# Output stage in one bank per group, parts of the preparation on ScalarE and GpSimd, one-hot places as outer products, and earlier priming

## The chip, the cores and the metric

One core of a Trainium2 chip runs the whole program in one launch. The metric is the device time in microseconds, taken over three runs. The core's engines are TensorE (PE, with its weight loads as PEld), VectorE (DVE), ScalarE (ACT), GpSimd (POOL) and SyncE, which issues DMAs.

## What is computed

The input X is 64 sequences of 64 tokens with 128 features, 4096 tokens in all. Four blocks follow each other, each on normalised rows and most of them added back to X:

```
1  step(h, x): aw = softmax([x,h] W_attn^T + b);  comb = relu([x, aw enc] W_comb^T + b)
               h = tanh(comb W_ih^T + h W_hh^T + b);  out = h W_out^T + b_out, and out = 0 after a stop
2  mixture of 16 experts on 8 rows of 512 tokens: top 2 by softmax; position = cumulative count;
   buf[e, pos] = x (dropped from position cap on); silu(buf Wg) * (buf Wfc) Wproj; y = sum_k p_k out[e_k, pos_k]
3  slot attention, 3 rounds: q = ln(slots) Wq; attn = softmax(k q) + 1e-8, divided by its sum; update; MLP
4  mixture of 8 experts over all tokens, top 2, weights cw (zero for the others): sum_e cw_e (silu(x Wg) * (x Wu)) Wd
```

## The kernel before

X lies in SBUF as 32 tiles of 128 tokens (`NT`), worked in 8 groups (`NG`) of 4 (`TPG`), 512 columns each, which is one bank of PSUM in float32. There is no scheduler: each engine has its own program, written by hand, and engines meet by semaphores alone. `after(eng, name, k)` waits until the count `name` has reached k + 3, where `prime` has put in the first two, so it is a buffer handed back; `phase_end` makes all four engines wait for each other. `in_order((f, lag), ...)` runs f for group step - lag at each step. `own` is an engine's wait for its own earlier writes.

In order of time, with the ends of the phases as the trace has them:

- Preparation, to 55.5 us. X is normalised on VectorE (`stats`, `normalise`; `root` is its square root on ScalarE) and transposed (`turn_x`, kept as f16 high part by ScalarE's `keep_x`, with `low_x` as the rest). W_comb's scale is bounded by magnitudes (`absx`, `mB`, `ctxmax`), and `fold` multiplies weights and contexts (8 times four products of 128x128, L1662, and a bias, L1667). `XL` takes the tokens' part of the scores (L1688). The routers' matrices of block 2 are folded through W_out (`WoX`).
- The scan of block 1, 64 steps in two halves, to 420.3 us.
- Output stage, phase 3, to 464.9 us. `hidden_out` on TensorE makes h W_out^T and, in 16 more columns, what the router of block 2 takes from it; `add_output` on VectorE adds it to X and takes the rows' mean and variance; `first_logits` on GpSimd takes the reciprocal root (`ln_rstd`) and puts the router's logits together; ScalarE copies logits out of PSUM (L819, L820) and normalises rows (`scale_rows`, L828).
- Routing, phase 4: the top two experts of each token, their counts, and the slot (`sd` with drops, `sc` without) as numbers.
- Dispatch, phase 5, 482.9 to 502.7: VectorE turns the numbers into one-hot matrices of 128 tokens by 128 slots (`places`, L607 and L612), TensorE multiplies them with the rows (L1046), ScalarE copies (L870).
- Experts of block 2, phase 6, to 536.5; the first three groups' collection weights are made here on VectorE (`ahead`).
- Collection to 563.6: weights (L661, L662, L664) turned by TensorE (L1088), products, added to X (L668). GpSimd stages outputs (L499) and then begins on the slots (`condition`, L508).
- Slot attention of block 3 as one sequence of 8 groups times three rounds (`attn`, L727), to 856.4.
- Routing of block 4 on VectorE (`route`, L549 to L560, then to L777), to 864.4, then its experts: TensorE products L1208 in units of two halves, ScalarE's SiLU (`ffn_silu`), VectorE's product (`prod`, L803) and sum (`y_added`, L791).

## Time and profile before

| | us |
|---|---|
| median of 3 runs | 1162.68 (1162.34 to 1164.60) |
| profiled execution | 1161.85, its span 1160.1 |
| TensorE busy, share of span | 956.2, 82% |
| VectorE | 774.4, 67% |
| ScalarE | 566.4, 49% |
| GpSimd | 504.9, 44% |

A stage is read by itself: its engine with the least idle time sets its length. Granted clock is that of TensorE as a share of 2.4 GHz; 0.50 is 1.2 GHz. A row of the timeline gives start, duration, engine, line of the program, operation, output and inputs with their shape; the number behind x counts instructions, and a float32 product of TensorE appears as two of them.

### The profile page before, as it was taken

To read this page: it belongs to the slowest core of one execution; us is meant where nothing else is said; L and a number is where in the kernel's file an instruction comes from. 1 tells how busy PE (TensorE), PEld (TensorE's weight loads), DVE (VectorE), ACT (ScalarE), POOL (GpSimd) and SP (SyncE) were. 2 spreads that over 40 slices of the span, in tenths; PEclk is the share of its full clock that TensorE was granted. 3 is DMA by queue.
4 is the path that set the end of the run, shared out by engine and by line. 5 is a ranking of instruction groups with operands and counts; after the bars stand their busy time and mean duration, and the time that the engine had idled before them with its cause. 6 is when DMAs were issued, how large, how long until landed. Compare 5 with 4: busy or idle time off the path is not lost.

```text
span 1160.1 us, 33506 instructions
## 1 busy us (share of the span) xinstructions
PE 956.2 (82%) x10789; PEld 754.2 (65%) x10789; DVE 774.4 (67%) x3165; ACT 566.4 (49%) x1787; POOL 504.9 (44%) x1033
## 2 busy tenths in 40 slices
PE   2899999999999997677817667567569999999998
PEld 1777777777777775424605445454458888888887
DVE  7755555565555544887799989899945555555555
ACT  2444444444444434256568888788652222222222
POOL 3198777777775315022385665847940000000000
PEclk9955555555555555698968878878659999999999
DMA  5000000000000010204000000000000000000000
GB/s 190 1 1 0 0 0 0 0 0 0 0 0 0 0 55 1 73 1 181 2 1 2 1 1 2 1 2 1 1 1 2 9 9 9 9 0 9 9 9 9
DMA packets 3880, 17.17 MB, mean 15 GB/s; under 512 B 1008, under 2 KB 1136, under 8 KB 3056
## 3 DMA queue, kind: packets, MB, share of 16 engines
q1 hardware_dynamic: 3824, 16.52, 3.7%
q8 instruction: 23, 0.38, 0.1%
q14 instruction: 33, 0.27, 0.1%
HBM read 14.42 MB, written 2.10 MB: 14 GB/s over the span
## 4 chain that ended last, share of the span: by engine, by line
PE 30%; DVE 16%; POOL 7%; issue 3%; ACT 3%; ACTq 0%; DVEq 0%; POOLq 0%; PEldq 0%
PE bank L1208 15%; PE bank L1201 10%; DVE bn L453 3%; DVE R L739 2%; POOL rs L466 2%; POOL rs L517 1%; DVE mv L457 1%; DVE ring L727 1%; POOL ring L526 1%; DVE ring L612 1%; DVE R L746 1%; POOL nm L464 1%; POOL ve L465 1%; DVE attn_top L716 1%; PE bank L1062 1%
## 5 line engine op out<-in xcount | busy, mean ns | idle before, releaser
L984 ACT ACTIVATE ring<-bank 128x512 f32<-128x512 f32 x128 | 76.5, 598 | 217.0 <-PE bank L1208 210.5
L1208 PE MATMUL bank<-zT_high_,weights_halves 128*128 x512 | 165.6, 405 | 6.5 <-DVEq L320 3.3
L803 DVE TENSOR_TENSOR ring<-ring,bank 128x512 f32<-128x512 f32 x128 | 88.1, 688 | 68.3 <-PE bank L1208 47.5
L1712 PEld LDWEIGHTS bank<-awb,W1B 128*128 128x128 f16 x4096 | 119.0, 104 | 22.2 <-issue 21.5
L1712 PE MATMUL bank<-awb,W1B 128*128 128x4 f16 x4096 | 129.6, 167 | 0.4 <-DVE awb L1543 0.4
L1201 PEld LDWEIGHTS bank<-W1B,ring 128*128 128x128 f32 x1024 | 123.1, 192 | 4.6
L1201 PE MATMUL bank<-W1B,ring 128*128 128x128 f32 x1024 | 123.4, 275 | 0.0
L791 DVE SCALAR_TENSOR_TENSOR X<-bank,R,X 128x128 f32 x256 | 72.1, 345 | 65.0 <-PE bank L1201 65.0
L1208 PEld LDWEIGHTS bank<-zT_high_,weights_halves 128*128 128x128 f32 x512 | 93.1, 191 | 24.0 <-issue 7.2
L1208 PE MATMUL bank<-zT_low,weights_halves 128*128 x256 | 101.0, 394 | 0.0
L1635 ACT ACTIVATE h<-bank,b_h 128x32 f32<-128x32 f32 x128 | 36.7, 287 | 111.3 <-PE bank L1730 111.3
L1549 DVE TENSOR_REDUCE nmax<-bank 32x1 f32<-32x64 f32 x128 | 27.2, 212 | 71.9 <-PE bank L1736 71.9
L517 POOL TENSOR_TENSOR rs<-ve,mhalf 128x4 f32<-128x4 f32 x64 | 72.1, 1127 | 5.3
L1172 PE MATMUL bank<-wsq,ring 128*128 128x128 f32 x192 | 34.2, 332 | 43.6 <-ACT ring L955 43.6
L1722 PE MATMUL bank<-odd_even,weight 32*64 32x32 f32 x512 | 54.0, 292 | 19.1 <-ACT weight L1631 2.0
L1128 PE MATMUL bank<-ident,ring 128*128 128x128 f32 x224 | 45.6, 340 | 27.1 <-ACT ring L932 24.6
L1128 PEld LDWEIGHTS bank<-ident,ring 128*128 128x128 f32 x224 | 33.5, 176 | 46.9 <-ACT ring L932 26.4
L1722 PEld LDWEIGHTS bank<-odd_even,weight 32*64 32x64 f32 x512 | 40.6, 199 | 35.8 <-issue 34.0
L932 ACT ACTIVATE ring<-R,rs 128x128 f32<-128x128 f32 x192 | 61.3, 402 | 2.5 <-POOL rs L517 2.4
L453 DVE BATCH_NORM_STATS2 bn<-R 128x6 f32<-128x128 f32 x288 | 61.9, 278 | 0.8
L1172 PEld LDWEIGHTS bank<-wsq,ring 128*128 128x128 f32 x192 | 28.8, 230 | 49.2 <-ACT ring L955 48.7
L1628 ACT ACTIVATE bank<-bank,nmax 32x64 f32<-32x64 f32 x128 | 34.3, 268 | 48.5 <-DVE nmax L1549 48.5
(395 smaller groups left out, 2307.2 us busy)
## 6 DMA issues: line engine op xcount, KB each, us to landing
X<-x_dram SPq DMA_DIRECT2D x4, 512.0 KB, 5.7
R<-ctxT_dram SPq DMA_DIRECT2D x1, 2048.0 KB, 12.5
R<-ctx_tok_dram SPq DMA_DIRECT2D x1, 2048.0 KB, 7.7
R<-condb_dram SPq DMA_DIRECT2D x1, 2048.0 KB, 7.9
W1B<-wgu_dram SPq DMA_DIRECT2D x1, 2048.0 KB, 13.2
out_dram<-X SPq DMA_DIRECT2D x8, 256.0 KB, 2.0
W1B<-wgf_dram SPq DMA_DIRECT2D x1, 1024.0 KB, 4.6
W1B<-wdn_dram SPq DMA_DIRECT2D x1, 1024.0 KB, 15.2
```

The source lines that it names most:

```text
L453: own.do(dve.bn_stats(bn6[w][u][:, q], one(src, n * TPG + q)))
L517: root = pool.tensor_tensor(rs[0][u][:], ve[0][u][:], mhalf[:], ALU.pow)
L791: own.do(stt(one(X, j), bank[6 + e % 2][:, q * C:(q + 1) * C], one(cw, j)[:, e:e + 1], one(X, j), ALU.mult, ALU.add))
L803: tt(ring[2 + f][e % 2][:], ring[f][e % 2][:], bank[2 + f][:], ALU.mult).then_inc(S("prod"), 1)
L932: last = act.activation(dst, src, ACT.Copy, scale=rs[0][u][:, q:q + 1])
L984: act.activation(ring[f][e % 2][:], bank[f][:], ACT.Silu).then_inc(S("ffn_silu"), 1)
L1128: last = pe.transpose(bank[u][:, q * C:(q + 1) * C], src, ident[:])
L1172: last = mm(bank[4 + u][:, q * C:(q + 1) * C], ring[2][u][:, q * C:(q + 1) * C], W["w2"], start=True, stop=True)
L1201: last = mm(bank[6 + e % 2][:, q * C:(q + 1) * C], ring[2 + f][e % 2][:, q * C:(q + 1) * C], wdn[:, e * FC + f, :], start=(f == 0), stop=( ...
L1208: last = mm(ps, wgu2[w_][:, e, at:at + P], zT2[z_][:, ds(n * 512, 512)], start=(i == 0), stop=(i == 2))
L1712: last = mm(psC[g][:, 4 * p:4 * p + 4], EWp[i][:, g * (BG // 2) + p, :], awb[g][:, 2 * p:2 * p + 2, :].rearrange("p b k -> p (b k)"), star ...
L1722: last = mm(psT[b][i * NS:(i + 1) * NS], weight[b][:], odd_even[:, i], start=True, stop=True)
```

## The change

Eight edits, with what each does:

- Preparation. `ctxmax`, VectorE's maximum over magnitudes, becomes two sums of magnitudes on ScalarE (`sum_ctx`), each over half of the context. `low_x` goes from VectorE to GpSimd. The routers' transposes and folds go, on TensorE, from inside the loop over `XL` to ahead of the first `fold`, with their copies on ScalarE between `keep_x(4)` and `keep_x(5)`.
- Output stage. TensorE runs two loops: one with only the wide products, each group in its own bank and without waits, and one with the routers' small products, into the same bank once VectorE has taken the output out (`output_added`). GpSimd takes its reciprocal root first and waits for logits behind it.
- Routing and dispatch. Positions become one-hot rows of 8 slots (`place`, and `kept` with drops); the 128 places of a tile are the outer product of 16 experts and 8 slots (`crossed`), the second choice's on GpSimd.
- Experts and collection. The same outer product replaces the comparisons; the weights m1, m2 are multiplied into the one-hot experts first. GpSimd's `V` and `condition` wait for the last group's weights to be turned.
- Slot attention. Four scalings per group become one and an addition.
- Last experts. `y_added`, `prod` and `ffn_silu` are primed ahead of the routing.

TensorE at the start of the output stage, before (one group is two such threes; two groups shown):

```order
L1753 MATMUL bank<-tok,tri 128x32
L999 MATMUL bank<-ring,R 64x16 x4
L1001 MATMUL bank<-bout,ones 128x288
L1004 MATMUL bank<-ring,R 128x144 x2
L999 MATMUL bank<-ring,R 64x16 x4
L1001 MATMUL bank<-bout,ones 128x288
L1004 MATMUL bank<-ring,R 128x144 x2
```

and the change, from the sixth group's wide products to the second group's small ones:

```order
L996 MATMUL bank<-bout,ones 128x512
L999 MATMUL bank<-wsq,R 128x128 x4
L996 MATMUL bank<-bout,ones 128x512
L999 MATMUL bank<-wsq,R 128x128 x4
L1007 MATMUL bank<-ring,R 64x16 x8
L1008 MATMUL bank<-bout,ones 128x64
L1011 MATMUL bank<-ring,R 128x16 x4
L1007 MATMUL bank<-ring,R 64x16 x8
L1008 MATMUL bank<-bout,ones 128x64
```

The small products with bias now stand behind all eight wide groups rather than ahead of each half.

VectorE in dispatch, before:

```order
L607 TENSOR_SCALAR ring<-iota,rt 128x128 x4
L612 SCALAR_TENSOR_TENSOR ring<-iota,rt,ring 128x128 x4
L607 TENSOR_SCALAR ring<-iota,rt 128x128 x4
L612 SCALAR_TENSOR_TENSOR ring<-iota,rt,ring 128x128 x4
L607 TENSOR_SCALAR ring<-iota,rt 128x128 x4
```

and the change, the first of these the product of first choices of groups 0 and 1:

```order
L306 TENSOR_TENSOR ring<-R 128x512 x2
L623 TENSOR_TENSOR ring<-ring 128x512
L306 TENSOR_TENSOR ring<-R 128x512
L623 TENSOR_TENSOR ring<-ring 128x512
L306 TENSOR_TENSOR ring<-R 128x512
```

with GpSimd's program at the same place, where before nothing stood:

```order
L490 TENSOR_TENSOR R<-R 128x64
L492 TENSOR_TENSOR R<-R,rs 128x64
L306 TENSOR_TENSOR ring<-R 128x512 x8
L504 TENSOR_SCALAR sdx<-mvx 128x4
```

Per group eight operations of VectorE become two, and one of GpSimd joins them. The diff, cut to its core:

```diff
-        (m1, m2, i1, i2, sd1, sd2, sc1, sc2, ra, rb, rc, rd) = (rt[:, i, :] for i in range(12))
+        (m1, m2, i1, i2, ra, rb, rc, rd) = (rt[:, i, :] for i in range(8))
+        place1, place2, kept1, kept2 = (R7[:, 5 * NT * E0 + i * NT * CAP:5 * NT * E0 + (i + 1) * NT * CAP]
+                                        .rearrange("p (j s) -> p j s", s=CAP) for i in range(4))
...
+        def crossed(eng, to, picked, places, n):
+            js = slice(n * TPG, (n + 1) * TPG)
+            four = [P, TPG, E0, CAP]
+            return eng.tensor_tensor(to.rearrange("p (q e s) -> p q e s", q=TPG, e=E0),
+                                     picked[:, js].unsqueeze(3).to_broadcast(four),
+                                     places[:, js].unsqueeze(2).to_broadcast(four), ALU.mult)
         COUNTED = {"NAMF": ("z_stats", "z_rstd", "z_z"), "KAMF": ("z_turned", "z_zT"),
...
-                pool.wait_ge(S("logits_kept"), 2 + n + 1)
+                ln_rstd(pool, own, "a", 0, n, n, u)
+                pool.wait_ge(S("logits_kept"), n + 1)
                 own.do(pool.tensor_tensor(l_h[:, js], l_h[:, js], bc(keep[:, js], E0), ALU.mult))
                 own(pool.tensor_tensor(l_x[:, js], l_x[:, js], bc(sdx[:, js], E0), ALU.mult))
                 own(pool.tensor_tensor(l_h[:, js], l_h[:, js], l_x[:, js], ALU.add))
-                ln_rstd(pool, own, "a", 0, n, n, u)
...
+            for n in range(NG):
+                after(pool, "places", n - 2)
+                crossed(pool, ring[2][n % 2][:], oh2, kept2, n).then_inc(S("second_places"), 1)
...
-            after(pool, "weights_turned", AHEAD - 1)
+            after(pool, "weights_turned", NG - 1)
...
-                after(dve, "y", n)
-                after(dve, "logits_kept", n)
+                dve.wait_ge(S("y"), n + 1)
                 for q in range(TPG):
                     j = n * TPG + q
-                    own.do(stt(one(X, j), bank[2 * u + q // 2][:, q % 2 * EX:q % 2 * EX + C], keep[:, ds(j, 1)], one(X, j),
+                    own.do(stt(one(X, j), bank[n][:, q * C:(q + 1) * C], keep[:, ds(j, 1)], one(X, j),
                                ALU.mult, ALU.add))
                 own.sync_apart()
+                dve.nop().then_inc(S("output_added"), 1)
                 ln_stats(dve, own, "a", 0, n, n, u, X)
...
-            for k, (oh, i, sd, sc) in enumerate(((oh1, i1, sd1, sc1), (oh2, i2, sd2, sc2))):
+            iota8 = iota[:, 0:CAP].unsqueeze(1).to_broadcast([P, NT, CAP])
+            for k, (oh, place, kept) in enumerate(((oh1, place1, kept1), (oh2, place2, kept2))):
...
-                own(stt(sc, i, float(CAP), rc, ALU.mult, ALU.add))
-                own(tsc(sc, sc, 100.0 * CAP, None, ALU.add))
-                own(stt(sd, sc, 1.0, rb, ALU.add, ALU.mult))
-                own(tsc(sd, sd, -1.0, None, ALU.add))
+                own(tt(place, iota8, bc(rc, CAP), ALU.is_equal))
+                own.do(tt(kept, place, bc(rb, CAP), ALU.mult))
...
+            def first_places(n, u):
+                after(dve, "places", n - 2)
+                own.do(crossed(dve, ring[0][u][:], oh1, kept1, n))
...
-                for q in range(TPG):
-                    j = n * TPG + q
-                    own.do(tsc(ring[2][u][:, q * C:(q + 1) * C], iota[:], sd1[:, ds(j, 1)], None, ALU.is_equal))
+                dve.wait_ge(S("second_places"), n + 1)
                 own.sync()
-                for q in range(TPG):
-                    j = n * TPG + q
-                    cs = slice(q * C, (q + 1) * C)
-                    last = stt(ring[1][u][:, cs], iota[:], sd2[:, ds(j, 1)], ring[2][u][:, cs], ALU.is_equal, ALU.add)
-                last.then_inc(S("places"), 1)
-            in_order((places, 0))
+                tt(ring[1][u][:], ring[0][u][:], ring[2][u][:], ALU.add).then_inc(S("places"), 1)
+            in_order((first_places, 0), (places, 1))
             phase_end(dve, 5)
+            def weights_of(n, to, other):
+                own.do(crossed(dve, to, oh1, place1, n))
+                own(crossed(dve, other, oh2, place2, n))
+                return tt(to, to, other, ALU.add)
...
+            own.do(tt(oh1, oh1, bc(m1, E0), ALU.mult))
+            own.do(tt(oh2, oh2, bc(m2, E0), ALU.mult))
...
+                if p % 2 and p // 2 < AHEAD:
+                    weights_of(p // 2, ahead[p // 2], ring[2][0][:])
...
-                    own.do(tsc(ring[0][u][:, cs], iota[:], sc1[:, ds(j, 1)], m1[:, ds(j, 1)], ALU.is_equal, ALU.mult))
-                    own.do(tsc(ring[1][u][:, cs], iota[:], sc2[:, ds(j, 1)], m2[:, ds(j, 1)], ALU.is_equal, ALU.mult))
-                own.sync()
-                tt(ring[0][u][:], ring[0][u][:], ring[1][u][:], ALU.add).then_inc(S("weights"), 1)
+                weights_of(n, ring[0][u][:], ring[1][u][:]).then_inc(S("weights"), 1)
...
-                for q in range(TPG):
-                    cs = slice(q * NS, (q + 1) * NS)
-                    last = tsc(ring[4][u][:, cs], ring[4][u][:, cs], tb4[u][:, q:q + 1], EPS_ATTN,
-                               ALU.mult, ALU.add)
-                last.then_inc(S("attn"), 1)
+                e4 = ring[4][u][:, 0:TPG * NS]
+                own(tt(e4.rearrange("p (q s) -> p q s", s=NS), e4.rearrange("p (q s) -> p q s", s=NS), bc(tb4[u][:], NS),
+                       ALU.mult))
+                tsc(e4, e4, EPS_ATTN, None, ALU.add).then_inc(S("attn"), 1)
...
+            prime(dve, "y_added")
+            prime(dve, "prod", lead=2 * FC)
             after(dve, "f_logits_kept", NG - 1)
             route(dve, own, E1, 2)
...
+                act.wait_ge(S("first_router"), n + 1)
+                js = slice(n * TPG, (n + 1) * TPG)
+                for i, to in enumerate((l_h, l_x)):
+                    last = act.activation(to[:, js].rearrange("p j e -> p (j e)"), bank[n][:, i * TPG * E0:(i + 1) * TPG * E0],
                                           ACT.Copy)
                 last.then_inc(S("logits_kept"), 1)
...
-            in_order((keep_logits_parts, 0), (scale_rows, 1))
+            in_order((keep_logits_parts, 0), (scale_rows, 0))
...
+            prime(act, "ffn_silu")
             act.wait_ge(S("route_shifted"), 2)
...
-            def hidden_out(n, u):
-                after(pe, "a_stats", n - 2)
-                after(pe, "logits_kept", n - 2)
-                for i in range(2):
-                    ps, j = bank[2 * u + i], n * TPG + 2 * i
-                    for b in range(4):
-                        q, r = b // 2, b % 2
-                        mm(ps[r * NS:(r + 1) * NS, 2 * EX + q * E0:2 * EX + (q + 1) * E0], xhT[:, :, 2 * j + b], wr0c,
-                           start=True, stop=True)
-                    mm(ps[:, 0:2 * EX], ones3[:], bout3[0:3].unsqueeze(1).to_broadcast([3, 2, EX]), start=True,
-                       stop=False, skip_group_check=True)
-                    for q in range(2):
-                        last = mm(ps[:, q * EX:(q + 1) * EX], HT[:, 2 * (j + q):2 * (j + q) + 2, :].rearrange("p b t -> p (b t)"),
-                                  WoX, start=False, stop=True, skip_group_check=True)
+            def hidden(j):
+                return HT[:, 2 * j:2 * j + 2, :].rearrange("p b t -> p (b t)")
+            for n in range(NG):
+                mm(bank[n][:], ones3[:], bout3[0:3, 0:C].unsqueeze(1).to_broadcast([3, TPG, C]), start=True, stop=False,
+                   skip_group_check=True)
+                for q in range(TPG):
+                    last = mm(bank[n][:, q * C:(q + 1) * C], hidden(n * TPG + q), W["WoT"], start=False, stop=True,
+                              skip_group_check=True)
                 last.then_inc(S("y"), 1)
-            in_order((hidden_out, 0))
+            for n in range(NG):
+                pe.wait_ge(S("output_added"), n + 1)
+                ps_h, ps_x = (bank[n][:, i * TPG * E0:(i + 1) * TPG * E0] for i in range(2))
+                for b in range(2 * TPG):
+                    q, r = b // 2, b % 2
+                    mm(ps_x[r * NS:(r + 1) * NS, q * E0:(q + 1) * E0], xhT[:, :, n * 8 + b], wr0c, start=True, stop=True)
+                mm(ps_h, ones3[:], bout3[0:3, C:EX].unsqueeze(1).to_broadcast([3, TPG, E0]), start=True, stop=False,
+                   skip_group_check=True)
+                for q in range(TPG):
+                    last = mm(ps_h[:, q * E0:(q + 1) * E0], hidden(n * TPG + q), Wo_router, start=False, stop=True,
+                              skip_group_check=True)
+                last.then_inc(S("first_router"), 1)
...
+            def low_x(n):
+                pool.wait_ge(S("xh_kept"), n + 1)
+                hi, lo = (xh16[:, :, n * 8:(n + 1) * 8, k] for k in range(2))
+                own.do(pool.tensor_tensor(lo, xhT[:, :, n * 8:(n + 1) * 8], hi, ALU.subtract))
...
             for name, scaled in (("WhhT", 0), ("WihT", 4)):
                 if scaled:
+                    for n in range(5):
+                        low_x(n)
                     pool.wait_ge(S("dve_prepared"), scaled)
...
+            for n in range(5, NG):
+                low_x(n)
+            own.sync()
...
-            dve.wait_ge(s_ctx, 16)
-            own(dve.tensor_reduce(ctxmax[:], ctxT, AX_X, ALU.max, apply_absolute_value=True))
-            tsc(mB, mB, ctxmax[:], None, ALU.mult).then_inc(S("dve_prepared"), 1)
+            dve.wait_ge(S("ctx_summed"), 2)
+            tsc(mB, mB, ctx_sum[:, 0:1], ctx_sum[:, 1:2], ALU.mult, ALU.add).then_inc(S("dve_prepared"), 1)
...
-            low_x(0)
-            low_x(1)
...
                 ew_low(n)
-                if n + 2 < NG:
-                    low_x(n + 2)
...
+            act.wait_ge(s_ctx, 16)
+            def sum_ctx(i):
+                half_ = slice(i * NT * C // 2, (i + 1) * NT * C // 2)
+                act.activation(W1B[:, half_], ctxT[:, half_], ACT.Abs, accum_out=ctx_sum[:, i:i + 1])\
+                    .then_inc(S("ctx_summed"), 1)
+            keep_x(1)
+            sum_ctx(0)
             root(2)
-            for n in range(1, 4):
-                keep_x(n)
+            keep_x(2)
+            sum_ctx(1)
+            keep_x(3)
             root(3)
             keep_x(4)
+            act.wait_ge(S("router_turned"), 1)
+            act.activation(ring[3][0][:, 0:2 * C + E0], bank[6][:, 0:2 * C + E0], ACT.Copy)\
+                .then_inc(S("router_turned_kept"), 1)
+            act.activation(b_outX[:, 0:C], ROW["b_out"], ACT.Copy)
+            act.wait_ge(S("router_folded"), 1)
+            act.activation(Wo_router, bank[5][:, 0:E0], ACT.Copy)
+            act.activation(b_outX[:, C:EX], bank[5][:, E0:2 * E0], ACT.Copy).then_inc(S("router_folded_kept"), 1)
...
+            pe.wait_ge(S("centre"), 1)
+            pe.transpose(bank[6][:, 0:C], W["WoT"], ident[:])
+            pe.transpose(bank[6][:, C:2 * C], ROW["b_out"], ident[:])
+            mm(bank[6][:, 2 * C:2 * C + E0], centre[:], wr0[:], start=True, stop=True).then_inc(S("router_turned"), 1)
+            pe.wait_ge(S("router_turned_kept"), 1)
+            for k, rows_ in enumerate((Wo_rows, b_out_col)):
+                last = mm(bank[5][:, k * E0:(k + 1) * E0], rows_, wr0c, start=True, stop=True)
+            last.then_inc(S("router_folded"), 1)
             pe.wait_ge(S("dve_prepared"), 3)
             for n in range(NG):
+                if n == 1:
+                    pe.wait_ge(S("router_folded_kept"), 1)
                 fold(n)
                 if n == 0:
...
-                if n == 1:
-                    pe.wait_ge(S("centre"), 1)
-                    pe.wait_ge(S("ew_taken"), 6)
-                    pe.transpose(bank[6][:, 0:C], W["WoT"], ident[:])
-                    pe.transpose(bank[6][:, C:2 * C], ROW["b_out"], ident[:])
-                    mm(bank[6][:, 2 * C:2 * C + E0], centre[:], wr0[:], start=True, stop=True)\
-                        .then_inc(S("router_turned"), 1)
-                if n == 5:
-                    pe.wait_ge(S("ew_taken"), 7)
-                    pe.wait_ge(S("router_turned_kept"), 1)
-                    for k, rows_ in enumerate((Wo_rows, b_out_col)):
-                        last = mm(bank[4][:, k * E0:(k + 1) * E0], rows_, wr0c, start=True, stop=True)
-                    last.then_inc(S("router_folded"), 1)
```

## Rows read from the trace of the kernel before

**Rows 1.** Windows by stage: length, each engine's busy time, TensorE's granted clock, DMA

```profile
core 0: us, PE busy (x) PEld busy (x) DVE busy (x) ACT busy (x) POOL busy (x), PEclk, DMA share, GB/s
...
420.30:464.90 44.60, 36.95 (x209) 27.91 (x209) 19.09 (x97) 17.60 (x67) 22.52 (x64) 0.50 0.10 36
...
482.90:502.70 19.80, 11.17 (x128) 9.54 (x128) 15.58 (x64) 9.96 (x17) 0.00 (x0) 0.83 0.00 1
...
563.60:856.40 292.80, 182.85 (x1408) 138.22 (x1408) 257.83 (x1201) 225.98 (x668) 201.80 (x295) 0.79 0.00 1
...
864.40:1160.10 295.70, 291.83 (x1789) 259.65 (x1789) 160.19 (x384) 76.52 (x128) 0.00 (x0) 0.99 0.02 7
```

**Rows 2.** Timeline, preparation, VectorE and ScalarE: start, us, line, idle before

```profile
21.99 4.42 DVE L1489 TENSOR_REDUCE ctxmax<-R 128x1 f32<-128x4096 f32 x1
...
20.62 0.63 ACT L1584 ACTIVATE R<-bank 128x512 f32<-128x512 f32 x1
29.20 0.21 ACT L1596 ACTIVATE sdx<-sdx 128x8 f32<-128x8 f32 x1 [7.96 <-DVE sdx L1451]
```

**Rows 3.** Timeline, preparation, TensorE: the folds and a routers' fold

```profile
31.37 2.08 PE L1662 MATMUL bank<-wsq,R 128*128 128x128 f32 x8 [2.94 <-DVE wsq L1498]
...
36.71 1.06 PE L1662 MATMUL bank<-wsq,R 128*128 128x128 f32 x8
...
41.21 1.16 PE L1662 MATMUL bank<-wsq,R 128*128 128x128 f32 x8
...
42.62 1.16 PE L1662 MATMUL bank<-wsq,R 128*128 128x128 f32 x8
...
51.81 0.62 PE L1702 MATMUL bank<-ring 128*128 128x16 f32 x4
```

**Rows 4.** Timeline, collection, VectorE and GpSimd at once

```profile
547.83 0.33 DVE L661 TENSOR_SCALAR ring<-iota,rt 128x128 f32<-128x128 f32 x1
...
549.48 1.13 DVE L664 TENSOR_TENSOR ring<-ring 128x512 f32<-128x512 f32 x1
...
554.76 0.69 DVE L664 TENSOR_TENSOR ring<-ring 128x512 f32<-128x512 f32 x1
...
549.45 0.61 POOL L499 COPY ring<-R 128x512 f32 x1 [1.88 <-PE bank L1096]
...
553.12 1.26 POOL L508 TENSOR_TENSOR R<-R,rows 128x512 f32<-128x512 f32 x1
```

**Rows 5.** Timeline, output stage, TensorE: two halves of a group begin

```profile
427.23 0.76 PE L999 MATMUL bank<-ring,R 128*64 128x16 f32 x8
...
429.53 0.77 PE L999 MATMUL bank<-ring,R 128*64 128x16 f32 x8
```

**Rows 6.** Timeline, output stage, GpSimd: first and last of a group's eight operations

```profile
428.25 0.22 POOL L464 TENSOR_SCALAR nm<-mv 128x4 f32<-128x4 f32 x1 [1.73 <-DVE mv L457]
...
431.13 0.32 POOL L479 TENSOR_TENSOR R<-R 128x64 f32<-128x64 f32 x1
```

**Rows 7.** Timeline, routing of block 4, VectorE: the last of it

```profile
863.72 0.42 DVE L777 TENSOR_TENSOR R<-R 128x256 f32<-128x256 f32 x1
```

**Rows 8.** Timeline, dispatch, VectorE: two groups' first operations

```profile
487.20 0.88 DVE L607 TENSOR_SCALAR ring<-iota,rt 128x128 f32<-128x128 f32 x4 [0.22 <-PE bank L1046]
...
489.17 0.88 DVE L607 TENSOR_SCALAR ring<-iota,rt 128x128 f32<-128x128 f32 x4
```

**Rows 9.** Waits, 538 to 564, TensorE: total, times, longest

```profile
PE bank L1088 <- DVE ring L664: 3.5, 3, 2.3
```

**Rows 10.** Timeline, slot attention, VectorE: one group's scalings

```profile
622.60 0.74 DVE L727 TENSOR_SCALAR ring<-ring,attn_inv 128x64 f32<-128x64 f32 x4
```

**Rows 11.** Timeline, start of the last experts, TensorE

```profile
859.51 1.22 PE L1208 MATMUL bank<-zT_high_,weights_halves 128*128 x2 [3.16 <-ACTq L320]
...
864.47 1.19 PE L1208 MATMUL bank<-zT_high_,weights_halves 128*128 x2 [3.31 <-DVEq L320]
...
869.19 0.62 PE L1208 MATMUL bank<-zT_high_,weights_halves 128*128 x2
```

43 lines of the change are left out of this document (5 added, 38 removed).

## The prediction

> **What bounds the kernel now.** I read the busy shares by stage first, then in each stage that the change touches the timeline of the engine that is full there, then the waits. [rows 1] is the table by stage: no engine is full over the whole program, so each stage needs a sum of its own. In the output stage (420.3 to 464.9) TensorE is busy 36.95 of 44.6 us at a granted clock of 0.50, that is 1.2 GHz; the missing 7.65 us are its last wait, after its work is done. In dispatch (482.9 to 502.7) VectorE has 15.58 of 19.8 us and GpSimd nothing. In the slot-attention stage, 292.8 us, VectorE (257.8) and ScalarE (226.0) are both near full. In the last 296 us TensorE is busy 291.8 at a clock of 0.99; nothing the change does can shorten that stretch, only its start. The scan (55.5 to 420.3) is untouched. So the change is a matter of the stages' edges, and of five stages of 8 groups each.
>
> All sums go against the profiled execution: 1161.85 us, span 1160.1. The median of the runs is 1162.68, 0.83 more; I carry the difference over unchanged.
>
> **Preparation.** VectorE loses one reduction of 128x4096, 4.42 us [rows 2], which stands in the chain weights, fold scale, first fold: the first fold waits 2.94 us for VectorE's `wsq` [rows 3]. In its place ScalarE sums magnitudes twice over 128x2048. By the 128x512 activation at 0.63 us [rows 2], a quarter of the size, that is an estimated 2 us each; ScalarE is idle for 8 us just there [rows 2], but the root of the statistics of the third piece now stands behind them, some 2 us later, and the normalisation of tiles stands behind that. Of 4.4 us I keep 1.5 to 3. The eight `low_x` subtractions leave VectorE and go to GpSimd, where the nearest row, a 128x512 operation on two inputs, took 1.26 us [rows 4]; five of them now stand ahead of GpSimd's own split of WihT. Against that stands a lock that [rows 4] shows: the VectorE add of 128x512 (L664) takes 0.69 us alone, but 1.13 when a GpSimd copy of 0.61 us runs from the same moment. What VectorE and GpSimd do at once from SBUF is so paid one after the other. Four of the eight subtractions fall beside VectorE's work on the critical chain and may cost it up to 1 us each. The routers' matmuls leave the loop of context products, where TensorE has no gap: two of its products (the trace lists each float product twice, so x4) took 0.62 us there [rows 3], with two transposes and one more about 1 us. They now stand ahead of the first fold, where TensorE waits anyway. Sum: 1.5 to 3 gained on the reduction, 1 on the routers, 1 to 3 paid for root and lock. I take -1.5, with -3.6 and +0.5 as ends.
>
> **Output stage.** Before, TensorE's period is 2.30 us for half a group, two tiles: 4 small products (L999), the bias (L1001), two of 128x144 (L1004); one half begins at 427.23, the next at 429.53 [rows 5]. Sixteen halves are 36.9 us, and the engines behind add the rest. The clock stays at 0.50 though TensorE has no gap.
>
> After, a first loop makes only the wide products, 8 groups of one bias of 128x512 and four 128x128. The folds of the preparation have this very shape: at 1.2 GHz the four took 2.08 us, at 36.71 1.06, and from 41.21 on, with the clock at 2.4 GHz, a whole group takes 1.41 (41.21 to 42.62) [rows 3]. So two groups of about 2.15 and one between, then five of 1.41, less the overlap of the last: 12.3 us. The first routers' group (8 of 64x16, a bias, 4 of 128x16) then ends 1.75 later, by half of [rows 5]'s 1.5 for the 8 and twice 0.62 for the four, less overlap, and its two copies 0.5 after that: t0 + 14.6. From there GpSimd sets the pace, since it now has logits for 8 groups one after the other: the eight operations of a group, reciprocal root and four products on logits, run from 428.25 to 431.45, 3.2 end to end [rows 6]. Before, it idled 1.73 us ahead of such a group for VectorE's `mv` [rows 6]. 14.6 + 7 x 3.2 = 37.0, and 2.6 for the last scaling of rows and copies: 39.6. TensorE's routers' groups hardly limit this even at 1.2 GHz: the 8 small ones take 1.5 (two times 0.76 [rows 5]), the bias some 0.4 (what 2.30 leaves beside them), the four narrow ones 1.2 to 2.08 (by 31.37 [rows 3], eight times as wide), 3.1 to 4.0, and I take 3.5. Before 44.57: gain 4.9. Its lower end: if the clock stays at 1.2 GHz, the first loop is 8 x 2.15 = 17.2 and routers' groups of 3.5 are 28, 45.2 + 2 = 47.2 in all: +2.7.
>
> **Routing.** Per choice four operations of 128x32 go and two of 128x256 come; operations of this size take 0.42 us [rows 7], the small ones 0.18: 0. The table turns from numbers to one-hot places.
>
> **Dispatch.** Before, VectorE is the pace: per group four comparisons (L607, 0.88 us) and four compare-and-add (L612) of 128x128, and one group begins at 487.20, the next at 489.17: 1.96 [rows 8]. After, VectorE has two operations of 128x512 per group (0.6 net each, by L664 [rows 4]) and GpSimd the third (1.26 at the end, some 1.1 net by L508 [rows 4]). If the two engines ran freely, the pace would be TensorE's (1.4 us per group, 11.17 / 8 [rows 1]): -3.9. But [rows 4] says they exclude each other: 0.6 + 0.6 + 1.1 = 2.3 to 2.4 per group, 0.45 more than 1.96, over 7.5 groups +3.5. I take +3.5, since the rows show the very pair of engines with the very size.
>
> The Trainium skill ("SBUF — State Buffer", the rule on the port pair that VectorE and GpSimd share) states the same as a rule: the pair is held exclusively by one of them for a whole instruction, and a VectorE operation with two SBUF inputs is among those that need it. By that rule the dispatch loses 3.5 us, as the rows say; without it it would gain 3.9. It speaks against this edit and against `low_x`.
>
> **Experts and collection.** Experts: two operations of 128x512 more at the start (+0.4, they also shift the stage's first waits), per odd p three of 128x512 instead of 9 over two p: 0, bounds +-1, from their difference in price. Collection: the weights are three operations of 128x512 (1.95) instead of 8 small and one (from 547.83 to 550.61 in [rows 4], 0.4 of it the lock's); TensorE's waits for them, 3.5 us in 3 waits [rows 9], vanish. GpSimd's L508 now starts only after the last weights are turned, which takes its collision away; what hangs on it, the slots' noise, is wanted well after. I take -3.4 (-3.8 to -2).
>
> **Slot attention.** 24 times four scalings of 128x64 (0.74 us for the four, some 0.65 until the next operation may start [rows 10]) become one of 128x256 (0.42 [rows 7], 0.45 with its handoff) and a plain one of 128x256, 0.2: no change. The new operation has two SBUF inputs, where the old took its factor as a scalar, so it can be held up by GpSimd, by 0.44 us as L664 was [rows 4], but VectorE is not alone in being full: 0, bounds +-1.5.
>
> **The start of the last stage.** Before, the priming of `ffn_silu`, `prod` and `y_added` stands behind the routing on each engine, so TensorE waits 3.16 us for ScalarE's count and, after one unit of 1.9 us, 3.31 us for VectorE's [rows 11], which has its last routing operation at 863.72 [rows 7]. After, both stand ahead. TensorE starts at about 856.5 and runs four units of about 1.9 at 1.2 GHz until bank and buffer must be given back: VectorE's first product can come at 864.1 at the earliest. The sixth unit, before at 869.19 [rows 11], then begins at 864.95. Gain 4.2; lower end 2.2, if VectorE or the clock holds it a second time.
>
> **Sum.** -1.5 - 4.9 + 0 + 3.5 + 0 - 3.4 + 0 - 4.2 = -10.5: 1151.4 for the profiled execution and 1152.2 as the median. The terms' ends (2 here, 1.5 there), not all on one side, give 1148.5 to 1156.
>
> **Rivals.**
> - *The ports do not exclude.* The products with a repeated operand read only 128x32 and 128x8 elements, so GpSimd may leave room for VectorE; against it, L499, a copy with one input, held it up too. Dispatch -3.9 rather than +3.5, preparation 2 better: 1142.8. Chance 0.14.
> - *The clock stays at 1.2 GHz in the output stage.* Before, it did over 44 us with TensorE busy throughout [rows 1, 5]; for the rise speaks only that the same wide shape raised it in the folds [rows 3]. The output stage is then +2.7 rather than -4.9: 1159.8 (1163.8 with routers' groups of 4.0). Chance 0.14.
> - *Slower: GpSimd's product with both operands repeated.* No row has such an access; if it costs 3.0 us rather than 1.26, GpSimd sets dispatch at 3.0 a group, and with the lock VectorE's 1.2 come on top: 4.2 instead of 2.4, over 7.5 groups 13.5 more than forecast, so 1165.7. It ends above before from 2.6 us per product (10.5 / 7.5 = 1.4 more than 1.2). GpSimd's rows of this size (0.61 to 1.26 [rows 4]) speak against it. Chance 0.06.
>
> **How the numbers follow.** Forecast 0.66. The likeliest is 1152.2. The first rival alone lies below 1146 and the third above 1160; the range 1146 to 1160 takes in the forecast with its ends and the second rival, and leaves out the 0.20 of the others. A measurement of this kernel tells 0.2% from no change, 2.3 us: below 1160.4 is faster. Faster has the forecast, the first rival and most of the second: 0.89; same takes a piece of the second and of the forecast's tail: 0.07; slower the third and no more: 0.04, as part of it only reaches no change.
>
> **What the profile after would show.** Output stage: granted clock 1.0 after its first groups, 12 to 13 us until the first small products, and GpSimd without gaps at 3.2 us a group. Dispatch: GpSimd's 8 products 1.2 us each and VectorE's of 128x512 lengthened to 1.1 or more beside them. Collection: no wait of TensorE for weights. The last stage: first product right behind the routers' copy and no wait for ScalarE's or VectorE's sequencer. The forecast is wrong if the clock of the output stage reads 0.50 throughout, if VectorE's products in dispatch stay at 0.69, or if slot attention's length moves by more than 1.5 us, since that stage is a third of the time and I priced it at nothing.

## The result

The changed kernel took 1158.03 us in the median (1155.93 to 1161.16, 8 runs) against 1164.60 (1162.34 to 1166.65, 8 runs) for the kernel before, run beside it. The ratio is 0.9942, interval 0.9927 to 0.9957, so 6.7 us less. I had predicted 1152.2 with a range of 1146 to 1160. The sign and the range held. Of the 10.5 us that the sum promised, 6.7 came, or 5.9 in the two profiled executions (1161.85 and 1155.93), and the terms did not come as the sum had them.

The table by stage of the changed kernel, to be read beside [rows 1]. Columns are the stretch, its length, busy time of TensorE, its weight loads, VectorE, ScalarE and GpSimd, then TensorE's granted clock:

```profile
core 0: us, PE busy (x) PEld busy (x) DVE busy (x) ACT busy (x) POOL busy (x), PEclk, DMA share, GB/s
...
419.74:461.87 42.13, 37.88 (x272) 33.47 (x272) 18.44 (x97) 16.71 (x53) 22.49 (x64) 0.66 0.11 39
...
479.50:502.77 23.27, 13.32 (x128) 11.70 (x128) 16.31 (x17) 9.96 (x17) 12.47 (x8) 0.71 0.00 1
...
535.63:560.03 24.40, 21.70 (x224) 19.06 (x225) 16.52 (x24) 18.70 (x33) 6.89 (x10) 0.89 0.55 217
560.03:853.70 293.67, 184.94 (x1408) 138.50 (x1408) 257.73 (x1151) 225.84 (x668) 204.78 (x295) 0.78 0.00 1
```

The output stage's clock is 0.66 rather than 0.50, and dispatch now has GpSimd in it for 12.5 us. The lengths of all stages, each from the end of the last instruction of one phase to that of the next:

| stage | before | changed | difference | predicted |
|---|---|---|---|---|
| preparation | 54.44 | 54.20 | -0.2 | -1.5 |
| scan | 365.22 | 365.54 | +0.3 | 0 |
| output stage | 45.16 | 42.13 | -3.0 | -4.9 |
| routing | 17.84 | 17.64 | -0.2 | 0 |
| dispatch | 20.05 | 23.27 | +3.2 | +3.5 |
| experts of block 2 | 33.10 | 32.86 | -0.2 | 0 |
| collection | 27.85 | 24.40 | -3.5 | -3.4 |
| slot attention | 292.69 | 293.67 | +1.0 | 0 |
| from there to the 21st product of the last experts' first stage (seventh unit) | 13.97 | 10.64 | -3.3 | -4.2 |
| the rest | 287.31 | 287.36 | 0 | 0 |

**Output stage.** TensorE's timeline, with [rows 3, 5] for before:

```profile
420.61 2.08 PE L999 MATMUL bank<-wsq,R 128*128 128x128 f32 x8
...
425.39 1.16 PE L999 MATMUL bank<-wsq,R 128*128 128x128 f32 x8
...
433.51 1.34 PE L1007 MATMUL bank<-ring,R 128*64 128x16 f32 x16
...
434.91 1.06 PE L1011 MATMUL bank<-ring,R 128*128 128x16 f32 x8
...
439.74 1.89 PE L1011 MATMUL bank<-ring,R 128*128 128x16 f32 x8
```

The wide products went to 2.4 GHz from the third group on, as forecast. The first small ones began at 433.51, 13.4 us after the stage's first product, where I had 12.3. They took 1.34 + 1.06 = 2.4 us, where I had 1.75, and from 439.74 on the clock was back at 1.2 GHz, 3.26 us a group. GpSimd's timeline, with [rows 6]:

```profile
436.43 0.29 POOL L488 TENSOR_TENSOR R<-R,tok 128x64 f32<-128x64 f32 x1 [9.06 <-ACT R L822]
...
459.45 0.29 POOL L488 TENSOR_TENSOR R<-R,tok 128x64 f32<-128x64 f32 x1
```

It waits 9.06 us for the first logits and then takes 23.0 us for seven groups, 3.29 each without a gap. In this profile the mechanism is the predicted one, begun 1.7 us later and 0.09 a group slower.

**Dispatch.** VectorE (first three lines) and GpSimd, one group:

```profile
482.11 1.34 DVE L623 TENSOR_TENSOR ring<-ring 128x512 f32<-128x512 f32 x1
483.49 0.69 DVE L306 TENSOR_TENSOR ring<-R 128x512 f32<-128x512 f32 x1
484.32 1.34 DVE L623 TENSOR_TENSOR ring<-ring 128x512 f32<-128x512 f32 x1
...
483.54 1.57 POOL L306 TENSOR_TENSOR ring<-R 128x512 f32<-128x512 f32 x1 [0.63 <-DVE ring L623]
```

The period is 2.21 us (482.11 to 484.32) against 1.96 [rows 8]. GpSimd's product ends at 485.11, and VectorE's sum, issued at 484.32, ends at 485.66: it does its 0.55 us of work only once GpSimd is done.

The stage's +3.2 us is not all of this kind. VectorE's last sum ends 17.76 us after the stage's start, where its last operation ended after 16.40 before: 1.4 us later. The other 1.9 lie behind it, 5.51 instead of 3.65 us, and most of them are TensorE's. Its last two groups took 1.81 us each, where the three ahead of them and the last one of before took 1.16:

```profile
494.51 1.16 PE L1052 MATMUL bank<-ring,R 64*128 64x128 f32 x16 [1.04 <-DVE ring L623]
496.71 3.62 PE L1052 MATMUL bank<-ring,R 64*128 64x128 f32 x32 [1.04 <-DVE ring L623]
...
499.12 1.16 PE L1046 MATMUL bank<-ring,R 64*128 64x128 f32 x16 [0.80 <-DVE ring L612]
```

The last line is the kernel before. The granted clock was 0.75 behind the last sum, 1.00 before. In the second profiles of both kernels VectorE's part is the same to 0.2 us (17.76 and 16.56), and the part behind it is 5.51 and 4.55.

**Collection.** Of TensorE's waits for VectorE's weights [rows 9] none is left. Its longest wait there is for nothing that the profile shows, at the phase's start:

```profile
PE bank L1094 <- issue: 2.2, 1, 2.2
```

**Start of the last experts.** With [rows 7, 11]:

```profile
854.70 1.21 PE L1214 MATMUL bank<-zT_high_,weights_halves 128*128 x2 [1.00 <-issue]
...
863.11 0.70 PE L1214 MATMUL bank<-zT_high_,weights_halves 128*128 x2 [2.97 <-DVE ring L807]
...
862.27 1.29 DVE L807 TENSOR_TENSOR ring<-ring,bank 128x512 f32<-128x512 f32 x2 [0.57 <-DVE R L783]
```

TensorE starts 1.0 us after the routers' product, runs five units and waits 2.97 us for VectorE's first product, which comes right behind its routing.

### The profile page after: what moved, and what is told of

It is laid out like the page before. It is cut to its first block, busy times and chain, and to the rows that moved or that the text cites. A ratio compares the mean times of both kernels' runs of the same rounds, so it can differ in the third digit from the quotient of the medians.

```text
span 1154.2 us, 33485 instructions
## 1 busy us (share of the span) xinstructions
PE 962.4 (83%) x10853; PEld 763.4 (66%) x10853; DVE 760.3 (66%) x3010; ACT 568.9 (49%) x1774; POOL 531.9 (46%) x1049
## 4 chain that ended last, share of the span: by engine, by line
PE 51%; DVE 20%; ACT 11%; POOL 9%; issue 7%; DMA 1%; ACTq 0%; SPq 0%; DVEq 0%; POOLq 0%
PE bank L1214 15%; PE bank L1207 10%; PE bank L1748 5%; PE bank L1734 5%; ACT bank L1643 4%; PE bank L1746 4%; ACT weight L1646 3%; DVE bn L463 3%; DVE nmax L1556 2%; POOL rs L476 2%; PE bank L1739 2%; DVE R L743 2%; DVE rsum L1539 2%; POOL rs L530 1%; DVE mv L467 1%
## 5 line engine op out<-in xcount | busy, mean ns | idle before, releaser
L1724 PEld LDWEIGHTS bank<-awb,W1B 128*128 128x128 f16 x4096 | 119.0, 104 | 22.2 <-issue 21.5
L1134 PE MATMUL bank<-ident,ring 128*128 128x128 f32 x224 | 45.7, 340 | 27.6 <-ACT ring L934 24.6
## 6 DMA issues: line engine op xcount, KB each, us to landing
W1B<-wdn_dram SPq DMA_DIRECT2D x1, 1024.0 KB, 14.9
```

Of the source, the lines that this page charges most:

```text
L1134: last = pe.transpose(bank[u][:, q * C:(q + 1) * C], src, ident[:])
L1724: last = mm(psC[g][:, 4 * p:4 * p + 4], EWp[i][:, g * (BG // 2) + p, :], awb[g][:, 2 * p:2 * p + 2, :].rearrange("p b k -> p (b k)"), star ...
```

## The experiments

Theory: the change is held back by the lock between VectorE and GpSimd, in dispatch and in the preparation, and the output stage's gain hangs on when the clock rises. Rivals: GpSimd is simply slow with repeated operands; GpSimd sets the second half of the output stage whatever the clock; slot attention lost a microsecond to the new scaling. Ratios are to the kernel before, run beside each.

| run | median us | ratio | interval |
|---|---|---|---|
| a1_again, the changed kernel once more | 1161.60 | 0.9951 | 0.9930 to 0.9973 |
| a2_low_late | 1158.58 | 0.9930 | 0.9903 to 0.9957 |
| a3_psum_places | 1154.93 | 0.9889 | 0.9862 to 0.9917 |
| a4_dve_places | 1160.78 | 0.9942 | 0.9916 to 0.9967 |
| b1_free_places | 1153.10 | 0.9882 | 0.9853 to 0.9911 |
| b2_rstd_ahead | 1158.30 | 0.9919 | 0.9896 to 0.9942 |
| b3_attn_old | 1158.68 | 0.9930 | 0.9904 to 0.9955 |
| b4_late_prime | 1161.05 | 0.9952 | 0.9935 to 0.9969 |
| c1_out_old | 1158.10 | 0.9949 | 0.9931 to 0.9967 |
| c2_best | 1150.25 | 0.9872 | 0.9852 to 0.9893 |
| c3_best_old_out | 1151.23 | 0.9899 | 0.9882 to 0.9917 |
| d1_before_again | 1163.90 | 0.9993 | 0.9977 to 1.0009 |

With intervals of about 0.5% a ratio tells only the larger effects, so the stages' lengths in the profiles carry the argument. These are the lengths that vary, or that an experiment moved, in one profile each:

| run | preparation | scan | output | dispatch | slot attention |
|---|---|---|---|---|---|
| before | 54.4 | 365.2 | 45.2 | 20.1 | 292.7 |
| d1_before_again | 55.5 | 365.7 | 45.2 | 21.1 | 292.9 |
| changed | 54.2 | 365.5 | 42.1 | 23.3 | 293.7 |
| a1_again | 52.2 | 365.8 | 45.4 | 23.3 | 294.0 |
| a2_low_late | 51.2 | 365.8 | 43.0 | 22.9 | 293.0 |
| a3_psum_places | 53.2 | 371.3 | 42.0 | 17.3 | 292.8 |
| a4_dve_places | 54.8 | 368.3 | 45.7 | 21.5 | 294.7 |
| b1_free_places | 52.3 | 365.9 | 45.4 | 16.9 | 293.6 |
| b2_rstd_ahead | 52.4 | 365.9 | 45.0 | 22.4 | 292.8 |
| b3_attn_old | 54.1 | 365.6 | 42.0 | 23.2 | 292.7 |
| b4_late_prime | 54.2 | 371.3 | 45.7 | 23.2 | 293.5 |
| c1_out_old | 54.5 | 365.6 | 45.1 | 23.3 | 293.9 |
| c2_best | 52.5 | 365.8 | 40.8 | 16.9 | 293.8 |
| c3_best_old_out | 49.8 | 365.9 | 45.2 | 16.8 | 293.8 |

### The changed kernel again

No edit.

> The changed kernel itself, profiled a second time, to know how far a stage's length differs between two executions. Expected: the output stage 42.1 us, dispatch 23.3, collection 24.4, slot attention 293.7, each within 0.3 us, if these lengths are the kernel's own. If slot attention comes back to 292.7, the microsecond lost there is the execution's and not the new scaling's. If the folds of the preparation are at the faster clock one group earlier, the preparation is shorter by up to 1 us and its length is a matter of when the clock rises.

Measured: ratio 0.9951. Dispatch 23.3 and collection 24.7 are the kernel's own. The output stage is not: 45.4 us instead of 42.1. Its TensorE timeline shows why:

```profile
418.79 2.08 PE L999 MATMUL bank<-wsq,R 128*128 128x128 f32 x8
...
428.95 1.86 PE L999 MATMUL bank<-wsq,R 128*128 128x128 f32 x8
...
431.06 1.16 PE L999 MATMUL bank<-wsq,R 128*128 128x128 f32 x8
```

The same instructions run at 2.4 GHz from the sixth wide group on here, 12.3 us after the first began, and from the third on in the profile above, 4.8 us after it. Ten profiles have the two loops: the rise stands at the end of the second group in four of them, in the third in one, in or behind the fifth in five. The fall comes with the narrow products of the second or third routers' group in all ten. The preparation was 2 us shorter instead. So the gain of the output stage depends on something that the program does not set.

### low_x out of the way

```diff
                 if scaled:
-                    for n in range(5):
-                        low_x(n)
                     pool.wait_ge(S("dve_prepared"), scaled)
...
-            for n in range(5, NG):
+            for n in range(NG):
                 low_x(n)
```

> All eight low_x subtractions of GpSimd stand behind its split of WihT, none ahead of the first fold. Theory (lock): in the changed kernel VectorE's 0.35 us operation took 1.16, the 0.29 one 0.98, a row of 8 normalisations 3.13 rather than 2.14, each beside a low_x; without them the first fold begins some 2.5 us earlier (28 rather than 30.55) and GpSimd is done by 48, long before the scan at 54. Beside the later low_x VectorE adds one PSUM and one SBUF operand and stays at 0.69. Rival (the folds wait for ScalarE's sums): the first fold stays at 30.5. Both: the gain can be given back if the clock rises no earlier, then the preparation stays at 54.2.

Measured: the first fold began at 28.59 instead of 30.55. In the changed kernel a VectorE operation on two inputs stood beside a `low_x` so:

```profile
23.48 1.16 DVE L1498 SCALAR_TENSOR_TENSOR ring<-ident,b_cs,ring 128x128 f32<-128x128 f32 x1
...
23.20 1.28 POOL L1314 TENSOR_TENSOR R<-R 128x512 f16<-128x512 f32 x1 [1.56 <-ACT R L1591]
...
30.55 2.08 PE L1677 MATMUL bank<-wsq,R 128*128 128x128 f32 x8 [0.20 <-DVE wsq L1509]
```

and with the experiment:

```profile
22.69 0.35 DVE L1496 SCALAR_TENSOR_TENSOR ring<-ident,b_cs,ring 128x128 f32<-128x128 f32 x1
...
35.11 9.98 POOL L1314 TENSOR_TENSOR R<-R 128x512 f16<-128x512 f32 x8
...
28.59 2.05 PE L1675 MATMUL bank<-wsq,R 128*128 128x128 f32 x8
```

So the subtractions beside VectorE's chain cost 2.0 us before the first fold (I expected 2.5), and all eight are now over at 45.1, behind it. Not the whole of their delay came back: VectorE now waits 1.44 us for ScalarE's root, which stands behind the sums of magnitudes, where it waited 0.28. The operations that were held up are not only those on two inputs. Eight normalisations, each on one tensor of 128x128 in SBUF with two columns of factors, in the changed kernel and with the experiment:

```profile
19.37 3.13 DVE L1474 TENSOR_SCALAR R<-X,mvx,rsx 128x128 f32<-128x128 f32 x8
...
19.57 2.14 DVE L1472 TENSOR_SCALAR R<-X,mvx,rsx 128x128 f32<-128x128 f32 x8
```

In the changed kernel the longest of sixteen such operations took 1.33 us, where their median is 0.34; a `low_x` ran from 20.25 to 21.65. Three profiles with this order have 51.2, 52.5 and 49.8 us of preparation, nine with the changed kernel's order 52.2 to 54.8, mean 53.5. That is 2.3 us.

### Dispatch: who holds whom

The sum of two operands, of which one now lies in PSUM:

```diff
-                own.do(crossed(dve, ring[0][u][:], oh1, kept1, n))
+                own.do(crossed(dve, bank[4 + u][:], oh1, kept1, n))
...
-                tt(ring[1][u][:], ring[0][u][:], ring[2][u][:], ALU.add).then_inc(S("places"), 1)
+                tt(ring[1][u][:], bank[4 + u][:], ring[2][u][:], ALU.add).then_inc(S("places"), 1)
```

> Dispatch: VectorE writes the first choice's product to a free bank of PSUM, and so its sum reads one operand from SBUF and one from PSUM; everything else is as in the changed kernel. Theory (VectorE with two SBUF operands and GpSimd exclude each other): the sum falls from 1.34 to about 0.69 us beside GpSimd's product, the period of a group from 2.20 to 1.7 to 1.8, and dispatch from 23.3 to about 20 us. Rival (the sum is long because it waits for GpSimd's data, or GpSimd slows any operation of VectorE): the sum stays above 1.2 and the period at 2.2.

Measured, the groups of dispatch (line, operation, count, busy us, mean ns, idle before) and one operation of the timeline:

```profile
L306 POOL TENSOR_TENSOR ring<-R 128x512 f32<-128x512 f32 x8 | 12.4, 1565 | 19.0 <-DVEq L330 19.0
...
L623 DVE TENSOR_TENSOR ring<-bank,ring 128x512 f32<-128x512 f32 x8 | 5.5, 692 | 1.1 <-POOL ring L306 0.2
...
484.85 1.56 DVE L306 TENSOR_TENSOR bank<-R 128x512 f32<-128x512 f32 x1
```

The sum fell from 1.34 to 0.69 us beside GpSimd's product and dispatch from 23.3 to 17.3, more than I expected. Of these 6.0 us, 4.2 lie ahead of the end of the last sum (13.53 us into the stage rather than 17.76); the other 1.8 lie behind it, where TensorE's last two groups took 1.03 us each rather than 1.81. The sum did not wait for GpSimd's data before, since it still needs them. Nor does GpSimd slow every operation of VectorE: the sum with one operand in PSUM is as fast as with GpSimd idle (0.69, see a4 below). The product of VectorE still has two, and where one was issued late it took 1.56 us.

The other way round, everything on VectorE and GpSimd idle:

```diff
-            for n in range(NG):
-                after(pool, "places", n - 2)
-                crossed(pool, ring[2][n % 2][:], oh2, kept2, n).then_inc(S("second_places"), 1)
...
                 own.do(crossed(dve, ring[0][u][:], oh1, kept1, n))
+                own.do(crossed(dve, ring[2][u][:], oh2, kept2, n))
```

> Dispatch: VectorE makes both products and the sum, GpSimd nothing. Lock theory: three operations of 0.6 to 0.65 net, period 1.85 to 1.95, dispatch about 20.5 us, 2.5 to 3 us less than the changed kernel, though GpSimd's work was added to VectorE. Rival (GpSimd does relieve VectorE): three operations on one engine take longer than two, the period is over 2.2 and dispatch 24 us or more.

Measured: 21.5 us, 1.8 less than with GpSimd's help (I expected 2.5 to 3), at a period of 2.13 (I expected 1.85 to 1.95):

```profile
L306 DVE TENSOR_TENSOR ring<-R 128x512 f32<-128x512 f32 x16 | 10.3, 687 | 0.5 <-DVEq L330 0.3
L620 DVE TENSOR_TENSOR ring<-ring 128x512 f32<-128x512 f32 x8 | 5.5, 692 | 0.8
```

Handing a third of the work to GpSimd saved nothing. VectorE's last sum ends 17.10 us into the stage without the help and 17.76 with it. Only these 0.7 us are the engines' own; the other 1.1 lie behind the sum, where TensorE's granted clock was 0.89 here and 0.75 there.

What is left is GpSimd's 1.56 us per product: its own, or a wait for VectorE's product?

```diff
             prime(dve, "places")
+            kept_ps = bank[6][:, 0:NT * CAP].rearrange("p (j s) -> p j s", s=CAP)
+            own(dve.tensor_copy(kept_ps, kept1))
...
-                own.do(crossed(dve, bank[4 + u][:], oh1, kept1, n))
+                own.do(crossed(dve, bank[4 + u][:], oh1, kept_ps, n))
```

> Dispatch as in a3_psum_places, and VectorE's product now also reads its places from a copy in PSUM, so that none of VectorE's operations in the loop has two operands from SBUF. In a3 GpSimd's product took 1.56 us with a VectorE product of 0.70 beginning beside each. Theory (exclusive lock): 0.6 of the 1.56 is waiting, GpSimd's own cost is 0.95 to 1.0, its products shrink to that, and the period falls from 1.56 to what TensorE or VectorE need, 1.3 to 1.5; dispatch about 15.5 to 16.5 us rather than 17.3. Rival (1.56 is GpSimd's own cost for repeated operands): its products stay at 1.5 and dispatch at 17.3.

Measured:

```profile
L306 POOL TENSOR_TENSOR ring<-R 128x512 f32<-128x512 f32 x8 | 8.5, 1067 | 22.4 <-DVEq L330 19.4 <-DVE ring L625 2.9
...
L306 DVE TENSOR_TENSOR bank<-R,bank 128x512 f32<-128x512 f32 x8 | 5.5, 695 | 0.2
L625 DVE TENSOR_TENSOR ring<-bank,ring 128x512 f32<-128x512 f32 x8 | 5.4, 690 | 0.9
```

GpSimd's product takes 1.07 us with VectorE out of the way, so 0.5 of the 1.56 was waiting. The period stayed at 1.55, though, now that of VectorE's two operations and their handoff. So two numbers of this expectation were missed: the period (1.3 to 1.5) and dispatch, which went from 17.3 to 16.9 only (15.5 to 16.5); and GpSimd's product takes a little more than the 0.95 to 1.0. The rival on repeated operands is refuted: 1.07 is less than the 1.26 of [rows 4].

### Output stage

GpSimd's reciprocal root one group ahead:

```diff
-                ln_rstd(pool, own, "a", 0, n, n, u)
                 pool.wait_ge(S("logits_kept"), n + 1)
...
-            in_order((first_logits, 0))
+            in_order((lambda n, u: ln_rstd(pool, own, "a", 0, n, n, u), 0), (first_logits, 1))
```

> Output stage: GpSimd takes the reciprocal root of group n + 1 before the logits of group n, which fills its 9 us of waiting for the first logits once more. In the changed kernel GpSimd runs without gaps at 3.29 us a group from 436.4 on, and TensorE's small products at 3.26 to 3.28. Theory (GpSimd alone sets the pace of the second half): the stage is 1.9 us shorter, 40.2 us where the clock rises as early as in the first profile. Rival (TensorE at 1.2 GHz sets the same pace): the stage is shorter by less than 1 us, as GpSimd now waits for logits.

Measured: 45.0 us with the clock rising in the fifth group, 0.5 less than a1_again's 45.4 with the same rise. GpSimd now waits for logits twice:

```profile
POOL R L487 <- ACT R L821: 11.4, 2, 9.8
```

In c2_best, which holds the same edit and whose clock rose in the second group, the stage took 40.8, against 42.0 to 42.1 in the three profiles with that rise and without the edit: 1.3 less. So both are near the bound in the second half, GpSimd at 3.29 and TensorE at 3.26, and a gain for one engine runs into the other. The rival holds with the late rise, and with the early one the truth lies between.

The stage as before, in the changed kernel: the three pieces of each half together, as L999, L1001 and L1004 of the kernel before.

```diff
-            for n in range(NG):
-                mm(bank[n][:], ones3[:], bout3[0:3, 0:C].unsqueeze(1).to_broadcast([3, TPG, C]), start=True, stop=False,
...
+            prime(pe, "y")
+            def hidden_out(n, u):
+                after(pe, "a_stats", n - 2)
+                after(pe, "logits_kept", n - 2)
...
+            in_order((hidden_out, 0))
```

> The output stage, its logits and its row scaling written as before (64x16, bias and 128x144 products together, two banks in turn), the rest as in the changed kernel. In nine profiles the new form took 42.0 to 45.7 us, in two clusters: 42.0 to 43.0 where TensorE's clock rose after the second or third wide group, 45.0 to 45.7 where it rose in the fifth; mean 44.0. Theory (the new form gains only through the clock, and costs TensorE more at 1.2 GHz, since the narrow products load the hidden states a second time): the old form takes 45.2 us at a granted clock of 0.50 throughout, so the median is about 1 us over the changed kernel's. Rival (the new form gains 3 us whatever the clock): the old form is slower than 47 us or the median is 3 us over.

Measured, the stage by windows:

```profile
420.07:465.21 45.14, 36.95 (x209) 27.89 (x208) 19.25 (x97) 17.82 (x69) 22.52 (x64) 0.50 0.10 36
```

45.14 us at 0.50. With c3_best_old_out and the two profiles of the kernel before, four profiles of the old form lie at 45.1 to 45.2. Eight of the new form without b2's edit lie at 42.0 to 45.7, mean 43.9. The ratio, 0.9949, cannot be told from the changed kernel's 0.9942 and 0.9951. The clock stayed at 0.50 in all four of the old form and rose in all ten of the new. So what the two loops gain is the clock: 3 us where it rises in the second group, and a loss of 0.3 to 0.5 us where it rises in the fifth. At 1.2 GHz TensorE has more to do than before. It is busy 42.0 of the 45.4 us in a1_again, where the old form has 36.9 of 45.2, since the narrow products load the hidden states' weights once more.

### Slot attention

```diff
-                e4 = ring[4][u][:, 0:TPG * NS]
...
-                tsc(e4, e4, EPS_ATTN, None, ALU.add).then_inc(S("attn"), 1)
+                for q in range(TPG):
+                    cs = slice(q * NS, (q + 1) * NS)
+                    last = tsc(ring[4][u][:, cs], ring[4][u][:, cs], tb4[u][:, q:q + 1], EPS_ATTN,
+                               ALU.mult, ALU.add)
+                last.then_inc(S("attn"), 1)
```

> Slot attention with the four scalings of 128x64 of before, the rest as in the changed kernel. In five profiles with the new form the stage took 292.8 to 294.7 us, mean 293.6, before 292.7. Theory (the new form costs 24 times some 0.04 us through its second SBUF operand): 292.7 or less. Rival (the difference is the execution's): 293 to 294.5, as with the new form.

Measured: 292.67 us, as the theory said. But c2_best and c3_best_old_out have the old form too, and took 293.8 each:

```profile
559.58:852.25 292.67, 185.01 (x1408) 139.31 (x1408) 257.65 (x1199) 225.57 (x668) 202.44 (x295) 0.78 0.00 1
```

```profile
552.71:846.50 293.79, 182.42 (x1408) 137.53 (x1408) 257.87 (x1199) 226.00 (x668) 202.28 (x295) 0.79 0.00 1
```

The first line is b3_attn_old's, the second c3_best_old_out's. With the new form the stage takes 292.8 to 294.7, with the old 292.7 to 293.8, so the form is not what moves it. VectorE's busy time is the same to 0.2 us. Why the two profiles of the kernel before are both at the short end stays open.

### The early release

```diff
-            prime(dve, "y_added")
-            prime(dve, "prod", lead=2 * FC)
             after(dve, "f_logits_kept", NG - 1)
...
             after(dve, "zT_kept", NG - 1)
+            prime(dve, "y_added")
+            prime(dve, "prod", lead=2 * FC)
...
-            prime(act, "ffn_silu")
             act.wait_ge(S("route_shifted"), 2)
...
             after(act, "zT_kept", NG - 1)
+            prime(act, "ffn_silu")
```

> The priming of y_added, prod and ffn_silu stands behind the routing again. Theory (the counts alone hold TensorE): it waits about 3.2 and 3.3 us again, the sixth unit begins 12.8 us after the routers' last product rather than 9.4, and the time is 3.3 us longer than the changed kernel's. Rival (the start is bound by VectorE's first product anyway): the difference is under 1.5 us.

Measured: both waits are back,

```profile
866.28 1.22 PE L1214 MATMUL bank<-zT_high_,weights_halves 128*128 x2 [3.16 <-ACTq L330]
...
871.23 1.19 PE L1214 MATMUL bank<-zT_high_,weights_halves 128*128 x2 [3.31 <-DVEq L330]
```

and the 21st product begins 13.98 us after the routers' last product rather than 10.64: 3.3 us, as expected. The ratios (0.9952 and 0.9942) are too coarse for it.

The gain at the start is not always kept, however. From the routers' last product to the end of the program the kernel before takes 303.7 and 303.9 us in its two profiles, and this experiment 303.9. With early priming it is 300.5 or 300.6 in five profiles, 301.2 in c3_best_old_out, 302.0 to 302.2 in four (a2, a3, b2, b3), and 304.1 in c2_best. The sixth unit begins 9.4 us after the routers' last product in all eleven; what differs is the clock behind it. The changed kernel, then c2_best, from the seventh unit's last product on, the same 105 products:

```profile
864.34:880.58 16.24, 16.24 (x105) 14.58 (x104) 8.84 (x20) 4.18 (x7) 0.00 (x0) 1.00 0.00 1
...
856.44:874.51 18.07, 18.07 (x105) 16.20 (x104) 8.49 (x20) 4.18 (x7) 0.00 (x0) 0.89 0.01 1
```

So early priming is worth 3.3 us where TensorE keeps 2.4 GHz from its sixth unit on, about 1.7 in four of eleven profiles, and nothing in one.

### The versions put together

c2_best is b1, a2, b2 and b3 together in the changed kernel. c3_best_old_out has the output stage of c1 in place of b2.

> Four repairs on the changed kernel: no VectorE operation with two SBUF operands in dispatch (b1), low_x behind GpSimd's split of WihT (a2), reciprocal root one group ahead (b2), the four scalings in slot attention (b3). From their stages: dispatch 16.9 rather than 23.3, first fold 2.0 us earlier, output stage 0.5 to 1.9 us shorter, slot attention 0 to 0.9 shorter, in all 9 to 11 us below the changed kernel, ratio to before 0.984 to 0.987. Rival (what is gained in one stage is given back by the clock in the next): less than 7 us below.

> As c2_best, with the output stage as before (c1) in place of the new one and its repair. Theory: 1 to 2 us over c2_best. Rival: no difference that can be measured, as the new stage's gain hangs on when the clock rises.

Measured: 1150.25 and 1151.23 us, ratios 0.9872 and 0.9899. c2_best is faster than both kernels, 14.9 us below before by its ratio. By the ratios it is 8 us below the changed kernel (0.9942 - 0.9872 = 0.0070), or 9 by a1_again's 0.9951. The intervals, 0.0015 to 0.0021 to either side, are too wide to tell the 9 to 11 of the stages' sum from the rival's 7. The profile speaks for a part of the rival: its span is 5.3 us below the changed kernel's (1148.9 and 1154.2). Preparation, output stage and dispatch are 9.4 shorter, but the stretch from the routers' last product on is 3.6 us longer (304.1 and 300.5), and collection 0.6. Between the two output stages there is 1 us in the medians, and 3 by the ratios; the intervals overlap, so which is better is not shown.

### The kernel before again

> The kernel before, profiled a second time, so that its stages too have two executions. Expected: ratio 1.000 within 0.2%; output stage 45.1 to 45.2, collection 27.8, dispatch 20.0, start of the last stage to its sixth unit 14.0, each within 0.2. Theory (slot attention's length is the execution's: 292.7 to 294.7 in twelve profiles of the new kernels whatever the form of the scaling): it need not be 292.7 again. Rival (the kernel before has 292.7 of its own): 292.5 to 292.9.

Measured: ratio 0.9993; output stage 45.16 both times, slot attention 292.9, dispatch 21.1 rather than 20.1, collection 28.1 rather than 27.8, the start of the last stage 13.98:

```profile
421.21:466.37 45.16, 36.94 (x209) 27.90 (x208) 19.23 (x97) 17.83 (x69) 22.59 (x64) 0.50 0.10 36
483.76:504.87 21.11, 13.20 (x128) 11.39 (x128) 15.65 (x65) 9.96 (x17) 0.00 (x0) 0.76 0.00 1
```

In dispatch the clock was 0.76 rather than 0.83, so the expectation of 0.2 was too tight there, and the change's loss in dispatch is 2.2 to 3.2 us. Slot attention, 292.94, lies 0.04 us above the rival's 292.5 to 292.9 and inside the theory's range, so it decides nothing. Two profiles are few.

## Why the prediction was right or wrong

- **Dispatch, +3.5.** Right in its reason, and in size (+3.2, or +2.2 against the second profile of before) partly by luck. The period was 2.21 rather than 2.3 to 2.4, and the first group came 1.6 us later than before, since the two products ahead of it meet GpSimd's; together that made VectorE's last sum only 1.2 to 1.4 us later. The rest, 1.9 us or 1.0 against the second profile, came behind it, where TensorE had gone back to 1.2 GHz, which the sum did not have. The lock was read from one pair of rows [rows 4], and a3, a4 and b1 show it. The first rival, that the ports do not exclude, is refuted. What the Trainium skill says in "SBUF — State Buffer" on the shared port pair, that a VectorE operation with two SBUF inputs needs it, agrees with a3: the sum of 1.34 us fell to 0.69 when one of its two moved to PSUM.
- **Collection, -3.4.** Right: -3.5, and the waits are gone. Over seven profiles of the new kernels the stage took 24.4 to 25.3 us, so -2.5 to -3.5 against the first profile of before.
- **Start of the last experts, -4.2.** Mechanism right, term too large by 0.9. I had VectorE's first product hold the sixth unit until 8.5 us after the routers' last product (856.4 to 864.95). The trace has it begin at 863.11 behind 853.70, 9.4. Between VectorE's last routing operation (861.28 + 0.42) and its first product another 0.57 us pass, and TensorE waits for the end of that product. That the clock behind the sixth unit could take a part back, in five of eleven profiles by 1.5 us or more, was not in the term.
- **Preparation, -1.5.** On average right: nine profiles with the change's order have 53.5 us, two of before 54.4 and 55.5. In the two profiles first compared it was -0.2, since TensorE's clock rose a group later. The terms behind it: the first fold came 0.8 us earlier (31.37 to 30.55), and a2 shows that the lock took 2.0 of 2.8.
- **Output stage, -4.9.** This is the step that failed. "From there GpSimd sets the pace" was right. Three sizes were not. The first routers' group took 2.4 us and not 1.75, for the eight small products are no faster at 2.4 GHz: 1.34 us here, 1.35 from 441.56 on with the clock down, where I had taken half of the 1.5. The wide loop took 13.4 and not 12.3: I had a group at 1.2 GHz at 2.15, hardly more than its four products (2.08), and it took 2.54 (420.08 to 422.62), as its bias costs 0.5 more; and I took off an overlap at the end that isn't there. And the clock: I gave "stays at 1.2 GHz" 0.14 as a case by itself, but it is neither one nor the other. It rose in the second to the fifth group, by execution, and fell back within the first three routers' groups in each, where I had expected 1.0 from the first groups on. And TensorE, which I had as hardly limiting, needs 3.26 us a group at 1.2 GHz, as much as GpSimd's 3.29 (b2). Over eight profiles the term is -1.2, by the first profile -3.0.
- **Slot attention, 0.** The form of the scaling costs nothing that can be seen (b3, c2, c3). The stage took 292.7 to 294.7 us in fourteen profiles, up to 2 us over before, more than my bounds of 1.5 allowed for. What moves it stays open.
- **The third rival**, a slow product on GpSimd: refuted, 1.07 us alone and 1.57 under the lock.

Of the 10.5 us, 5.9 came in the first two profiles. The missing 4.6 are 1.9 in the output stage, 1.3 in the preparation, 1.0 in slot attention and 0.9 at the start of the last experts, less 0.5 in the others. By the mean of eight profiles the output stage alone lacks 3.7. That the range held rests in part on such terms going both ways from execution to execution.

## What to carry to other kernels

Before work goes from VectorE to GpSimd, ask whether what stays on VectorE beside it has two operands in SBUF. If it has, the two engines take turns, and the help made VectorE's last sum 0.7 us later in dispatch instead of earlier; one operand moved to a free PSUM bank made it 4.2 us earlier. That question is not enough by itself, since eight normalisations on one SBUF tensor also took 3.13 us beside GpSimd rather than 2.14: compare the duration of each operation with and without GpSimd beside it. A gain that rests on the TensorE clock rising within a short stage should be priced as a mean over executions, and one profile per kernel cannot tell it from luck: profile both kernels several times. And a stage that got shorter is not yet time gained: look whether the clock gives it back in the stages behind, as in the last stage of c2_best.

## What the runs showed of the hardware that I had not expected

**One VectorE instruction can wait behind many GpSimd instructions.** In a3_psum_places and b4_late_prime the scan took 371.3 us instead of 365.5, and all of it was one instruction. VectorE, then GpSimd, of a3_psum_places:

```profile
74.54 0.21 DVE L1556 TENSOR_REDUCE nmax<-bank 32x1 f32<-32x64 f32 x1 [0.63 <-PE bank L1748]
74.69 6.01 DVE L1560 TENSOR_TENSOR h<-h 128x32 f16<-128x32 f32 x1
80.62 0.14 DVE L1539 RECIPROCAL rsum<-esum 32x1 f32<-32x1 f32 x1
...
71.66 8.99 POOL L1353 TENSOR_TENSOR R<-X,tok 128x128 f32<-128x128 f32 x25
80.83 0.41 POOL L1359 TENSOR_TENSOR acc<-R 128x128 f32<-128x128 f32 x1 [0.18 <-POOL R L1353]
```

L1560, with two operands in SBUF, takes 0.2 to 0.5 us in its other turns. Here it took 6.01, until GpSimd's unbroken row of products ended at 80.65. In b4_late_prime it took 6.10, ending at 81.70, where GpSimd's row ended at 81.65. In a4_dve_places one such wait of 3.1 us ended the same way, and in the other profiles VectorE came in between two of GpSimd's instructions. The program has no semaphore that would hold VectorE there: its wait for GpSimd's row stands ahead of the tenth step, some 30 us later. So the lock, read from the times at which the two end, is not always passed on after one instruction. The 5.8 us are nearly as much as the whole change gained, in three of the twelve profiles of the new kernels and in neither of before. Neither the change nor the experiments touch that place. Whether a gap in GpSimd's row would prevent it wasn't tried.

**The clock.** The same wide products reached 2.4 GHz with the third group or with the sixth in identical programs (425.39 in one profile, 431.06 in the other, each from a start at 420.1 and 418.3), and during the narrow ones it went back to 1.2 GHz although TensorE had no gap.
